# ScalarE writes minus the maxima into the scores' bank ahead of TensorE, in place of TensorE's fourth score term

### What does this kernel compute?

```python
x = L0_attn_hidden_states                      # (1, 2048, 128)
xn = _layernorm(x)
# attention: 16 heads of 64
scores = jnp.einsum('bhqd,bhkd->bhqk', q, k) + rel_emb[buckets].transpose(2, 0, 1)[None]
attn = jax.nn.softmax(scores, axis=-1)
out = jnp.einsum('bhqk,bhkd->bhqd', attn, v) ; out @ Wo
# feed-forward: the best of 14 experts for each token
hid = gelu(xn @ w1[e] + b1[e]) ; (hid @ w2[e] + b2[e]) * softmax(xn @ router_w)[e]
x = x + attention(xn) + feed_forward(xn)
```

### What does the change do?

In 15 of a head pair's 32 blocks the first unit loses its fourth term. ScalarE writes minus the maxima into that unit's bank (two heads x 512 columns, in one instruction, or in two with the bias of each head where the keys are far on the right, whose exponential then takes one instruction), and TensorE accumulates three terms on top. The blocks are those from a chunk's third on in which neither the first unit nor the unit before it has a near bias. ScalarE needs the row in all 128 partitions: SyncE writes it to DRAM and reads it back spread over the partitions once a chunk. ScalarE writes the bank right behind the two exponentials of the block before, ahead of that block's copy out of `pb`; TensorE waits for this write where it waited for the exponential.

```diff
+def has_seed(c, b):
+    return b >= 2 and not any(near_window(c, key_tile(u)) for u in (BLOCK * b - 1, BLOCK * b))
+
+SEEDS = [(c, b) for c in range(CH) for b in range(BLOCKS) if has_seed(c, b)]
+
+def seeds_to(i, c, b):
+    return len(SEEDS) * i + sum(1 for at in SEEDS if at <= (c, b))
...
+        m_dram = nc.dram_tensor("minus_maxima", (2, QB), F32, kind="Internal").ap()
+        m_all = sb("m_all", [P, 2, QB])
...
+            def spread_row(i, c):
+                n = CH * i + c
+                if n:
+                    sp.wait_ge(pb_done, pb_at(i, (MROW, c)) if c else pb_at(i - 1, (MROW, CH)))
+                    sp.wait_ge(seeded, seeds_to(i, c, 0))
+                sp.dma_start(m_dram, m_row[c % 2][0:P:HALF, :].bitcast(F32)).then_inc(row_out, 16)
+                sp.wait_ge(row_out, 16 * (n + 1))
+                sp.dma_start(m_all[:, :, :], m_dram.unsqueeze(0).to_broadcast([P, 2, QB])).then_inc(m_in, 16)
...
             def scores(par, c, u):
                 terms = [(k_hi[par][:, keys], q_hi[:, cols]), (k_hi[par][:, keys], q_lo[:, cols]),
-                         (k_lo[par][:, keys], q_hi[:, cols]), (one_row[:, :], m_row[c % 2][:, :])]
+                         (k_lo[par][:, keys], q_hi[:, cols])]
+                seed = u % BLOCK == 0 and has_seed(c, u // BLOCK)
+                if not seed:
+                    terms.append((one_row[:, :], m_row[c % 2][:, :]))
                 for n, (k, q) in enumerate(terms):
                     for h in range(2):
-                        mm = pe.matmul(sc[u % 2][:, h, :], k[rows(h), :], q[rows(h), :], start=(n == 0),
-                                       stop=(n == len(terms) - 1), tile_position=(h * HALF, 0))
+                        mm = pe.matmul(sc[u % 2][:, h, :], k[rows(h), :], q[rows(h), :], start=(n == 0 and not seed),
+                                       stop=(n == len(terms) - 1), skip_group_check=True,
+                                       tile_position=(h * HALF, 0))
...
-                            if not (first and c == 0 and u < 2):
+                            if k == 0 and has_seed(c, b):
+                                pe.wait_ge(seeded, seeds_to(i, c, b))
+                            elif not (first and c == 0 and u < 2):
                                 pe.wait_ge(exp_done, n - 1)
                             scores(par, c, u)
...
-                if right_based(c, key_tile(u)):
+                if right_based(c, key_tile(u)) and not (u % BLOCK == 0 and has_seed(c, u // BLOCK)):
                     act.activation(p[:, 0, :], s[:, 0, :], ACT.Exp, bias=near_right[0])
                     act.activation(p[:, 1, :], s[:, 1, :], ACT.Exp, bias=near_right[1]).then_inc(exp_done, 1)
...
+            def seed(i, c, b):
+                u = BLOCK * b
+                act.wait_ge(m_in, 16 * (CH * i + c + 1))
+                act.wait_ge(exp_done, UNITS * i + T * c + u - 1)
+                if right_based(c, key_tile(u)):
+                    for h in range(2):
+                        a = act.activation(sc[0][:, h, :], m_all[:, h, :], ACT.Identity, bias=near_right[h])
+                else:
+                    a = act.activation(sc[0][:, :, :], m_all[:, :, :], ACT.Copy)
+                a.then_inc(seeded, 1)
...
                         exponential(i, first, c, BLOCK * b)
                         exponential(i, first, c, BLOCK * b + 1)
+                        if has_seed(c, b + 1) and b + 1 < BLOCKS:
+                            seed(i, c, b + 1)
```

More of the change, by code:

```diff
@@ L358, in build @@
         front_row = sem("front_row")
+        row_out = sem("row_out")
+        m_in = sem("m_in")
+        seeded = sem("seeded")
         scores_ready = sem("scores_ready")
@@ L513, in behind_hidden @@
                     load_first_layer(g + 1)
+            def spread_row(i, c):
[6 more added lines that the diff above has]
+                sp.dma_start(m_all[:, :, :], m_dram.unsqueeze(0).to_broadcast([P, 2, QB])).then_inc(m_in, 16)
+            sp.wait_ge(front_row, 1)
+            spread_row(0, 0)
             for i in range(PAIRS):
                 first, last = i == 0, i == PAIRS - 1
+                if i:
+                    spread_row(i, 0)
                 behind_outputs(i, 0)
@@ L523, in _ @@
                     load_wo(i + 1)
+                spread_row(i, 1)
                 behind_outputs(i, 1)
@@ L528, in _ @@
                 behind_hidden(i, 1)
+                spread_row(i, 2)
                 behind_outputs(i, 2)
@@ L533, in _ @@
                     load_emax(i + 1)
+                spread_row(i, 3)
                 behind_outputs(i, 3)
```

### Where does the old version spend its time?

The page is one execution under the profiler, slowest core; times in us unless marked ns, Lnnn a source line. Parts: engine busy times, 40 slices in busy tenths (PEclk is TensorE's granted clock), DMA queues, the critical chain, the costliest instruction groups (busy, mean ns, idle before and its releaser), DMA issues.

```text
span 1406.5 us, 26836 instructions
## 1 busy us (share of the span) xinstructions
PE 1367.0 (97%) x10675; PEld 772.6 (55%) x10675; DVE 887.0 (63%) x1870; ACT 703.1 (50%) x1077; POOL 1181.6 (84%) x538
## 2 busy tenths in 40 slices
PE   6899999999999999999999999999999999999995
PEld 2445555555555555555555556555655555555553
DVE  7676665666567666666666666666665666667632
ACT  2455445544455545544455544465455554455461
POOL 0489999998988888889877887778788999999996
PEclk9999999999999999999999999999999999999997
DMA  6000100001000031001001122111120001000001
GB/s 173 0 3 14 44 31 5 9 1 34 24 3 7 1 119 31 3 7 34 23 15 40 27 70 68 31 39 31 35 70 3 7 7 38 27 5 7 5 1 30
DMA packets 50733, 39.61 MB, mean 28 GB/s; under 512 B 12112, under 2 KB 46928, under 8 KB 50608
## 3 DMA queue, kind: packets, MB, share of 16 engines
q1 hardware_dynamic: 49584, 35.80, 8.9%
q0 software_dynamic: 1024, 2.10, 0.5%
HBM read 31.84 MB, written 6.05 MB: 27 GB/s over the span
## 4 chain that ended last, share of the span: by engine, by line
PE 79%; POOL 13%; DVE 3%; issue 2%; ACT 2%; POOLq 0%; DMA 0%; SPq 0%; DVEq 0%; ACTq 0%
PE sc L705 27%; PE ob L711 26%; POOL p_sum L614 11%; PE mb L688 10%; PE pb L672 4%; PE pb L720 2%; PE pb L737 2%; PE pb L681 2%; PE pb L728 2%; DVE mx L1215 1%; PE pb L696 1%; PE pb L824 1%; PE pb L834 1%; POOL p_sum L611 1%; POOL xs L628 1%
## 5 line engine op out<-in xcount | busy, mean ns | idle before, releaser
L614 POOL TENSOR_TENSOR p_sum<-p_sum,probs 128x1024 f32<-128x1024 f32 x448 | 1067.8, 2384 | 134.4 <-ACT probs L1029 59.0
L1215 DVE TENSOR_REDUCE mx<-mb 128x2 f32<-128x1024 f32 x331 | 404.7, 1223 | 209.6 <-PE mb L688 209.4
L711 PE MATMUL ob<-probs,v_sb 128*64 128x512 f32 x2048 | 487.7, 597 | 0.0
L1031 ACT ACTIVATE probs<-sc 128x1024 f32<-128x1024 f32 x256 | 248.6, 1023 | 330.5 <-PE sc L705 183.0
L1028 ACT ACTIVATE probs<-sc,e_near 128x512 f32<-128x512 f32 x256 | 176.3, 689 | 296.6 <-PE sc L705 175.9
L1220 DVE CUSTOM_DVE_ANT_0 mb<-mb,max_tables_sb 128x512 f32<-128x512 f32 x346 | 232.8, 710 | 111.9 <-issue 111.7
L711 PEld LDWEIGHTS ob<-probs,v_sb 128*64 128x64 f32 x2048 | 134.8, 137 | 199.7 <-issue 190.1
L688 PE MATMUL mb<-k_hi,q_hi 64*128 64x512 f32 x1008 | 229.6, 450 | 10.2 <-DVE mx L1215 5.4
L688 PEld LDWEIGHTS mb<-k_hi,q_hi 64*128 64x128 f32 x1008 | 94.6, 184 | 215.6 <-issue 117.8
L705 PE MATMUL sc<-q_hi,k_hi 64*128 64x512 f32 x1024 | 203.2, 393 | 0.0
L705 PE MATMUL sc<-q_lo,k_hi 64*128 64x512 f32 x1024 | 202.5, 391 | 0.0
(11 more groups left out here) (117 smaller groups left out, 777.2 us busy)
## 6 DMA issues: line engine op xcount, KB each, us to landing
max_tables_sb<-bias_by_distance SPq DMA_DIRECT2D x16, 576.0 KB, 4.2
w_sb<-in_L_ffn_w SPq DMA_DIRECT2D x58, 128.0 KB, 2.2
e_near<-bias_by_distance SPq DMA_DIRECT2D x16, 384.0 KB, 4.2
sorted_tokens<-zeros SPq DMA_DIRECT2D x1, 1856.0 KB, 11.4
b_t<-in_L_ffn_b SPq DMA_DIRECT2D x29, 64.0 KB, 3.0
sorted_outputs<-xs SPq DMA_DIRECT2D x7, 256.0 KB, 3.6
y<-in_L_attn_hidden_states SPq DMA_DIRECT2D x4, 256.0 KB, 3.3
out<-y SPq DMA_DIRECT2D x4, 256.0 KB, 2.2
```

Of the source, the lines that this page charges most:

```text
L614: pool.tensor_tensor(s[:, :, :], s[:, :, :], ring(r)[:, :, :], ALU.add).then_inc(p_summed, 1)
L711: mm = pe.matmul(ob[rows(h), :], v_sb[vpar][:, u, rows(h)], ring(T * c + u)[:, h, :], start=(u == 0), stop=(u == T - 1), tile_position=(0, ...
L1031: act.activation(p[:, :, :], s[:, :, :], ACT.Exp).then_inc(exp_done, 1)
L1215: dve.tensor_reduce(mx[c % 2][:, :, at, b], bank[:, :, :], AX.X, ALU.max).then_inc(mb_done, 1)
```

### How fast was the old version?

| | |
|---|---|
| time, median of 3 runs | 1407.17 us (1407.02 to 1408.65) |
| profiled execution: its time, its span | 1408.34 us, 1406.5 us |
| busy: PE, PEld, DVE, ACT, POOL | 97%, 55%, 63%, 50%, 84% |
| granted TensorE clock over the span | 0.992 of full speed |
| chain that ended last, whole span | PE 79%, POOL 13%, DVE 3%, issue 2%, ACT 2% |
| the same chain from 1150 us on | 62.6% of it in GpSimd's sums (`p_sum`, line 614) |
| GpSimd busy from 1207 to 1248 us | 38.94 of 41.00 us |

### What happened to the run time?

New time over old: 1.003, so close to no change.

| | before | after |
|---|---|---|
| time, median of 10 runs | 1407.70 us (1406.83 to 1410.57) | 1412.53 us (1410.30 to 1414.31) |
| ratio after / before | | 1.003, 95% interval 1.002 to 1.0039 |
| profiled execution: time, span | 1408.34, 1406.5 us | 1410.30, 1408.5 us |

A forecast was written before the change was run, and what follows sets the result against it. TensorE was taken to bound the kernel until about 1200 us, GpSimd's sums after; about 1.4 us gained and 6 lost, with an allowance for waits drawn too long, made 1 us slower: 1408 us, range 1396 to 1417.

The forecast's parts named there:

- What a dropped term is worth: TensorE's score matmuls: a dropped pair saves 0.23 us, not its duration of 0.39 us; 120 pairs make 27.9 us.
- TensorE finds the bank written in time: First score unit of the changed blocks: TensorE should find the bank already written by ScalarE; no size given.
- The delay of the copy: ScalarE's copy of keys or queries out of pb comes 1.0 to 1.15 us later, VectorE's subtraction behind it too.
- Six of fifteen blocks gain next to nothing, since near maxima pace them: Near-maxima blocks keep nearly nothing of 0.23 us; the two behind a keys copy lose about 0.5 us.
- Three blocks behind a queries copy keep nothing or lose 0.4 us: Three of a head pair's 15 changed blocks, behind a queries copy: keep nothing of 0.23 us or lose 0.4 us.
- The gain of an ordinary head pair: A head pair nets about 0.2 us where 3.5 us of matmuls were dropped.
- The loss in head pairs 4 and 5: The experts' task waits for the delayed subtraction: ten blocks lose some 0.6 us more each, 6 us.
- The allowance for waits drawn too long: Sum up to 1200 us, 1.4 us gained and 6 lost, eased to 1 us slower for waits drawn too long.
- GpSimd bounds the end: From about 1200 us GpSimd's sums bound the kernel; about 24 of the 27.9 us dropped lie ahead of that.
- The round trip through DRAM costs nothing: The row's trip through DRAM has ten microseconds and should cost nothing.

### Why the prediction of 1408 us, slower more likely than faster, came out at 1412.5

The main cause: ScalarE works in order, and its new write of minus the maxima into the scores' bank stood ahead of its copy of keys or queries out of the bank `pb`. That copy came 1.2 us later, VectorE's subtraction behind it too, and where the experts' matmuls wait for that subtraction TensorE stood still. In each of head pairs 4 and 5, which carry the experts' work, five blocks became 0.7 to 1.1 us longer, 4.5 us a head pair. The two head pairs lost 8.0 us net, more than the 5.45 us that the four ordinary head pairs ahead of the last one gained. With the write and the dropped terms left out in those two head pairs the kernel took 1403.8 us, with the write moved behind the copy 1397.2 us, against 1412.5 us as changed and 1408 us before. The Trainium skill, "PSUM — Partial Sum Buffer", section "Engine vs sequencer instructions", says that ScalarE's queue is strictly first in, first out; the trace agrees, as the copy started at 387.28 us, when the write ahead of it was all but done (at 387.37), though TensorE had filled `pb` by 385.87.

Blocks are named by chunk and block, as 2,5; ordinary head pairs are 1, 2, 3 and 6. In 15 of a head pair's 32 blocks TensorE does one score term less.

Point by point:

- **What a dropped term is worth: right.** It was put at 0.23 us, the step between matmul pairs, and not at the duration of 0.39 us. In ordinary head pairs, blocks limited by TensorE got 0.22 to 0.25 us shorter. The Trainium skill, "Perfetto Trace Analysis", section "Identifying the Most-Contended Engine", says that TensorE's matmul busy share is no good measure of how near a kernel is to its limit, because matmuls are pipelined. The trace before agrees that busy time misleads: one term's 512 pairs are busy for 202.0 us, 0.39 us each, while sixteen matmuls, eight pairs, step through in 1.86 us.
- **TensorE finds the bank written in time: right, with one exception.** Its weight loads waited for ScalarE's writes nine times in the whole run, 7.1 us. Seven of these waits lie in head pair 7, where GpSimd bounds the time, and one of 0.34 us in head pair 0. The exception is 0.68 us in head pair 4, ahead of block 3,7, where the write itself came late (the gelu, below). Writing every bank while keeping all four terms left each ordinary block without a delayed copy within 0.04 us.
- **The delay of the copy: right, a little short.** It was put at 1.0 to 1.15 us; behind a write in two instructions it was 1.23 us.
- **Six of fifteen blocks gain next to nothing, since near maxima pace them: right.** Blocks 2,5, 2,6, 3,5 and 3,6 gained 0.06 to 0.07 us each, and blocks 0,2 and 1,2, behind a keys copy, lost 0.41 and 0.36 us (some 0.5 us had been said). With three terms and no write at all, block 2,5 stayed at 5.19 us: the limit is VectorE's, not the write.
- **Three blocks behind a queries copy keep nothing or lose 0.4 us: wrong in two of three.** In ordinary head pairs blocks 0,3 and 1,3 kept 0.22 and 0.25 us; 3,3 kept nothing (+0.01 us), and with the write behind the copy it gained 0.27 us, so there the delay did cost the gain. In block 0,3 the queries' subtraction ended in time for the reduction of the maxima, ahead of which VectorE stood idle for another 0.31 us (head pair 2 of the changed kernel):

```profile
392.06 0.59 ACT L1009 ACTIVATE q_hi<-pb 128x512 fp32r<-128x512 f32 x1
...
392.69 0.69 DVE L1265 TENSOR_TENSOR q_lo<-pb,q_hi 128x512 fp32r<-128x512 f32 x1 [0.74 <-ACT q_hi L1009]
...
393.69 1.23 DVE L1273 TENSOR_REDUCE mx<-mb 128x2 f32<-128x1024 f32 x1 [0.31 <-PE mb L725]
```

- **The gain of an ordinary head pair: too small.** It was put at about 0.2 us and was 1.3 to 1.4 us. In head pair 2, six blocks gained 1.40 us together, as forecast (1.4); the three behind a queries copy gained 0.45 us where they were to gain nothing or lose up to 1.2 us; the four other near blocks gained 0.26 us where they were to gain nearly nothing; the two behind a keys copy lost 0.77 us where some 1.0 us had been said. So all three small errors point the same way, the queries copies' being the largest. The four head pairs gained 5.45 us where 0.8 was forecast.
- **The loss in head pairs 4 and 5: right in kind, too small.** Forecast were ten blocks with some 0.6 us more each, 6 us on top of an ordinary head pair's balance, so 5.6 us net for the two. The ten blocks lost 9.0 us, 0.75 us each more than the same blocks of head pair 2. With 2.0 us more behind the gelu (below), and less what other blocks gained, the two head pairs lost 8.0 us net.
- **The allowance for waits drawn too long: right for the ordinary head pairs alone, and too large.** The forecast's own terms, 1.4 us gained and 6 lost, make 4.6 us slower; it became 1 us slower by this allowance, which no row gave. From the start of head pair 0 to that of head pair 7 the changed kernel took 2.5 us longer, and the medians are 4.8 us apart. The waits had been drawn too long behind the queries' copies of ordinary head pairs, and too short in head pairs 4 and 5.
- **Not foreseen: the gelu.** In chunks 0 and 3 of head pairs 4 and 5 the gelu (an experts' step, with a table load ahead of it and one behind) follows a write on ScalarE, and everything behind it slides. In chunk 0 the keys' copy of block 5 slides, and block 0,6 got 0.78 us longer in both head pairs. With the write moved behind the copy it stayed at 6.67 us, and with three terms and no write at all it was 5.51 us, so the write is what costs; that it does so through the gelu is read from the timelines. The changed kernel, head pair 4, chunk 0, blocks 4 to 6:

```profile
729.68 0.68 ACT L1072 ACTIVATE probs<-sc,e_near 128x512 f32<-128x512 f32 x1
730.25 1.30 ACT L1098 ACTIVATE sc<-m_all,e_near 128x512 f32<-128x512 f32 x2
731.57 1.28 ACT L1080 ACT_TABLE_LOAD   x1
732.87 1.06 ACT L1080 ACTIVATE hid<-hid 128x1024 f32<-128x1024 f32 x1
733.95 1.28 ACT L1074 ACT_TABLE_LOAD   x1
735.24 1.02 ACT L1074 ACTIVATE probs<-sc 128x1024 f32<-128x1024 f32 x1
...
738.06 0.60 ACT L1009 ACTIVATE k_hi<-pb 128x512 fp32r<-128x512 f32 x1
...
738.70 0.69 DVE L1263 TENSOR_TENSOR k_lo<-pb,k_hi 128x512 fp32r<-128x512 f32 x1 [2.94 <-ACT k_hi L1009]
...
739.30 1.22 DVE L1273 TENSOR_REDUCE mx<-mb 128x2 f32<-128x1024 f32 x1
...
740.57 0.50 PE L725 MATMUL mb<-k_hi,q_hi 64*128 64x512 f32 x2 [1.12 <-DVE mx L1273]
```

  The same stretch of the kernel before:

```profile
733.51 0.70 ACT L1029 ACTIVATE probs<-sc,e_near 128x512 f32<-128x512 f32 x1
734.23 1.28 ACT L1037 ACT_TABLE_LOAD   x1
...
740.95 0.61 ACT L966 ACTIVATE k_hi<-pb 128x512 fp32r<-128x512 f32 x1
```

  The keys' copy starts 8.38 us after the start of the last exponential ahead of the gelu, where it started 7.44 us after it. In chunk 3 of head pair 4 another thing happens: the write for block 3,7 comes after the exponentials that slid behind the gelu, it ends at 882.92 us, and TensorE, which waits for it, starts at 882.97. With the write moved behind the copy block 3,6 was 0.94 us longer than before; in the changed kernel it was 0.48 us longer, as here:

```profile
881.88 1.04 ACT L1100 ACTIVATE sc<-m_all 128x1024 f32<-128x1024 f32 x1
...
882.97 0.50 PE L745 MATMUL sc<-q_hi,k_hi 64*128 64x512 f32 x2 [0.36 <-ACT sc L1100]
```

- **GpSimd bounds the end: right.** It was said that only 24 of the 27.9 us lie ahead of its stretch, that is, that what TensorE saves in head pair 7 counts for nothing. From the start of head pair 7 to the end it took 173.3 us before and 173.3 to 174.2 us in the changed kernel and its four variants, while TensorE's part of that, to the start of its last block, went from 146.2 us down to 143.5 us (three terms, no write) and up to 148.0 us (four terms and the write). So a shift ahead of head pair 7 reaches the end nearly whole: with three terms and no write head pair 7 started 16.4 us earlier and the span was 15.7 us shorter. In the changed kernel TensorE reached head pair 7 1.5 us later than before, GpSimd's last sum ended at 1398.0 us instead of 1396.1, and the span grew by 2.0 us.
- **The round trip through DRAM costs nothing: right.** With the write and the dropped terms left out in head pairs 4 and 5, but the transfers kept, these took 180.57 and 180.61 us, against 180.53 and 180.57 before.

The sum of the two traces, up to the start of head pair 7: the changed kernel started head pair 0 1.06 us earlier, gained 5.45 us in head pairs 1, 2, 3 and 6 and lost 7.98 us in 4 and 5, which is 1.46 us later. Head pair 0 gained nothing: with three terms and no write it took 168.4 us, with the write ahead of the copy 171.1 us. So the mechanism and the sign were right and the range held, but the nearness of the number owes something to luck: the gain in the ordinary head pairs was 4.6 us too small, the loss in head pairs 4 and 5 2.4 us too small, and 3.6 us of the forecast loss had been taken off without a row.

What stays open: the two profiled executions are 2.0 us apart, the medians 4.8 us. The profiled execution of the changed kernel is the fastest of its ten, 2.2 us below their median, and that of the kernel before is 0.6 us above its own, which is 2.9 us together. The changed kernel's executions differ in the granted clock (0.986 to 0.991), and between two traces of other executions 1.5 us of a difference lay in a single block of head pair 0, in a stretch with a clock of 0.83; whether the clock makes up the rest was not shown.

### What carries over to other kernels?

Work moved to an engine with half its time idle is still paid for where that engine works in order: look at what stands behind the new instruction and who waits for it, block by block, before counting what the other engine saves. Here the same write behind one 0.6 us copy instead of ahead of it turned 1412.5 us into 1397.2. And a term dropped from the bounding engine is worth its step, not its duration, and only in the blocks which that engine still bounds once the term is gone: 2.5 us of 3.5 us a head pair with the write left out altogether.

### What did the runs show of the hardware?

- Here a write from SBUF to PSUM on ScalarE took what an exponential from PSUM to SBUF took: 1028 ns against 1024 ns for 128x1024, 697 against 688 ns for 128x512 with a bias. The Trainium skill, "ScalarE: Activation LUTs", section "Step-by-step: what each stage is for", calls PSUM the faster port for ScalarE's output. These durations show no gain from it, but the two differ in what they read from as well, so no run here shows the output's part alone.
- Matmuls that accumulate onto what ScalarE wrote into the bank step at the same rate as those of a unit that TensorE starts itself: 0.23 us a pair in both. In the changed kernel the pairs of a written unit start at 387.86, 388.09 and 388.32 us, and those of the next unit, which no write preceded, at 388.56, 388.78 and 389.01 us.
